# Dealing out the second layer of a three-layer block anew over the engines, and writing its steps out

## The chip, the cores and the metric

The kernel runs on one core of a Trainium2 chip. Five engines work side by side from queues of their own: TensorE (matmul), VectorE, ScalarE, GpSimd (POOL in the profile) and SyncE, which here only starts transfers. They wait for each other through semaphores. The metric is device time in microseconds for one execution, the median of several runs.

## The reference, cut to what matters

Sixteen sequences of 64 tokens with 512 features go through three layers, each added to its input: cross-attention with 512 keys, a recurrent attention, and a mixture of eight experts of which each token uses two. The second layer is what the change touches:

```python
V = x                                     # x is layernormed here
K = jnp.exp(_linear(x, Wk1, bk1))
S = jnp.cumsum(K * V, axis=1) / (jnp.cumsum(K, axis=1) + 1e-06)
Q = jax.nn.sigmoid(_linear(x, Wq1, bq1))
O_ar = S * Q
E = concat([zero, V[:, 1:, :] - O_ar[:, :-1, :]])
K2 = _ma_k_activation(_linear(concat([zero, x[:, :-1, :]]), Wk2, bk2))
O_ma = jnp.cumsum(K2 * E, axis=1) * concat([zero, _ma_q_activation(Q)[:, :-1, :]])
return _linear(O_ar + O_ma, Wproj, bproj)
...
x = x + _L0_attn_ref(_layernorm(x), ...)
x = x + _L0_ffn_ref(_layernorm(x), ...)
```

## The kernel before, in words

Tokens are rows: 1024 of them in eight tiles of 128 partitions, kept in `resid`. A product in full precision is made of three matmuls: each operand is split into a rounded part (`_hi`, written by ScalarE) and the rest (`_lo`, VectorE's subtraction at L812), and `split_matmul` (L1286 to L1288) multiplies hi by hi, hi by lo and lo by hi.

The second layer works in four steps `g` of two tiles (256 tokens), and each step in two units `u` of two feature blocks. For a step the two normalised tiles (`xn2`) are transposed by TensorE (L1416), copied twice by ScalarE (L684, L685, rounded and whole), and the rest is taken by VectorE. `unit_products` (L1419) then makes keys, queries and second keys of a unit: three products of 24 matmuls of 256 columns. `gates` (L688) on ScalarE turns them into an exponential and two tangents. On VectorE a unit's chain is `chain_front` (L1005: scan of the keys, the constant 1e-6, reciprocal), `chain_middle` (L1015: scan of key times value, product) and `chain_back` (L1023: four elementwise operations, a scan, one more). Key times value itself is GpSimd's (L482). The unit's output is rounded by ScalarE (`mixed_high`, L703), its rest taken by VectorE (`mixed_rest`, L1048). `second_output` projects both units of a step on TensorE (L1435: two tiles of twelve matmuls of 512 columns) and adds to `resid` on VectorE (L1054). Then the rows are normalised for the third layer: statistics on VectorE (L1063, L1067), the power on GpSimd (`third_norm`, L476), the normalisation on VectorE (`third_normed`, L1071), a copy into `xn3` by GpSimd (L492) for SyncE to store, and the router's logits: TensorE transposes (L1444), ScalarE copies (L711), TensorE multiplies (L1452), ScalarE copies the eight columns (L716).

Nothing plans the order: each engine has a hand-written `step(g)` (GpSimd L500, ScalarE L722, VectorE L1088, TensorE L1460), run by `steps` (L257) as step 0, a hardware loop over steps 1 and 2 with addresses from a register, and step 3. In a step g TensorE makes unit 0's products, projects step g-1, makes unit 1's products, transposes step g-1's normalised rows and step g+1's new ones, and multiplies for the router. VectorE's order in a looped step is:

```python
mixed_rest(g - 1, 1)
chain_front(g, 0); chain_middle(g, 0); chain_back(g, 0)
second_output(g - 1); second_normed(g + 1); third_stats(g - 1)
mixed_rest(g, 0); third_means(g - 1); third_normed(g - 1)
chain_front(g, 1); turned2(g + 1); chain_middle(g, 1); chain_back(g, 1)
```

The projection's bias is added to `resid` by GpSimd row by row (L505). The layer's weights come through two raw buffers; the third (`wk2`) is started once the first has been split. After step 3 the routing follows, a chain of small VectorE operations that begins at L1148 with all logits, and then the experts, whose first gather waits for the stored rows and the routing.

Of the kernel before, what the change touches and what calls it, by code (L numbers as in the profile page):

```python
# [5 lines left out]
P = 128  # L6
TOK, D, B, SEQ, KEYS = 1024, 512, 16, 64, 512
HEADS, DK = 16, 32
C = D // P
NT = TOK // P  # L10
# [20 lines left out]
LINKS = 11  # L31
# [17 lines left out]
def program(nc, x, ctxT, mask, wq, bq, wk, wv, bv, wf, bf, wq1, bq1, wk1, bk1, wk2, bk2, wproj, bproj, router,  # L49
# [5 lines left out]
    with ExitStack() as stack:  # L55
# [21 lines left out]
        meanvar2, rstd2 = sb("meanvar2", [P, NT, 2], F32), sb("rstd2", [P, NT], F32)  # L77
        stats3, meanvar3, rstd3 = sb("stats3", [P, 2, 6], F32), sb("meanvar3", [P, 2, 2], F32), sb("rstd3", [P, 2], F32)
# [48 lines left out]
        with ExitStack() as b_scope:  # L127
            def sbb(name, shape, dt):
# [8 lines left out]
            x2T_hi, x2T_lo = sbb("x2T_hi", [P, C, STEP], F32R), sbb("x2T_lo", [P, C, STEP], F32R)  # L137
            xn2 = sbb("xn2", [P, 2, D], F32)
            unit = [P, 2 * STEP]
            key_exp, query_tanh, key2_tanh, key_value, mixed_out = (  # L140
                [sbb(f"{n}{u}", unit, F32) for u in range(2)]
                for n in ("key_exp", "query_tanh", "key2_tanh", "key_value", "mixed_out"))
            key_sum, key_inv, value_sum, state, o_ar2, err, key_err, err_sum, o_ma2 = (
                sbb(n, unit, F32) for n in ("key_sum", "key_inv", "value_sum", "state", "o_ar2", "err", "key_err", "err_sum",
                                            "o_ma2"))
            o_hi, o_lo = sbb("o_hi", [P, C, STEP], F32R), sbb("o_lo", [P, C, STEP], F32R)
            carry, bproj_row = sbb("carry", unit, F32), sbb("bproj_row", [P, D], F32)
            xn3_now, x3T = sbb("xn3_now", [P, 2, D], F32), sbb("x3T", [P, 2, D], F32)
# [25 lines left out]
            turn2 = [keys1[0], queries1[0]]  # L174
            swap = [placed(b_scope, "psum", f"swap{n}", [P, 512], F32) for n in range(2)]

        with ExitStack() as c_scope:
# [32 lines left out]
            "l2_hi", "l2_lo", "wp_split", "xn3_stored", "bproj_in", "tables_made", "order_made"))  # L210
        bn2, mv2, rstd2_step, rstd2_done, xn2_done = (sem(n) for n in ("bn2", "mv2", "rstd2_step", "rstd2_done", "xn2_done"))
        bn3, mv3, rstd3_step, rstd3_done, xn3_done, xn3_kept = (
            sem(n) for n in ("bn3", "mv3", "rstd3_step", "rstd3_done", "xn3_done", "xn3_kept"))
        t2_mm, t2_hi, t2_lo, l2_mm, l2_act, kv_done, links, o_hi_done, o_lo_done = (
            sem(n) for n in ("t2_mm", "t2_hi", "t2_lo", "l2_mm", "l2_act", "kv_done", "links", "o_hi_done", "o_lo_done"))
        bproj_added, wp_mm, l2_done, col_scaled = (sem(n) for n in ("bproj_added", "wp_mm", "l2_done", "col_scaled"))
# [39 lines left out]

        def steps(engine, step):  # L257

            step(0)
            with engine.Fori(1, STEPS - 1) as g:  # L260
                step(g)
            step(STEPS - 1)
# [42 lines left out]
        def _(sp):  # L305
# [48 lines left out]
            def normed_row(i):  # L354
                sp.wait_ge(xn3_kept, i + 1)
# [33 lines left out]
        def _(pool):  # L389
# [7 lines left out]
            nc.gpsimd.memset(eps_tile[:, :], EPS).then_inc(zeros_made, 1)  # L397
            pool.wait_ge(zeros_made, 7)
# [42 lines left out]
            def second_norm(n, tiles):  # L441
                pool.wait_ge(mv2, tiles.stop)
                nc.gpsimd.tensor_scalar(rstd2[:, tiles], meanvar2[:, tiles, 1], EPS, None, ALU.add).then_inc(rstd2_step, 1)
# [32 lines left out]
            def third_norm(g):  # L476
                pool.wait_ge(mv3, g * 2 + 2)
                nc.gpsimd.tensor_tensor(rstd3[:, :], meanvar3[:, :, 1], eps_tile[:, :], ALU.add).then_inc(rstd3_step, 1)
# [3 lines left out]
            def key_times_value(g, u):  # L482
                n = g * 2 + u
                pool.wait_ge(l2_act, n * 3 + 1)
                if not at_start(g):
                    pool.wait_ge(links, (n - 1) * LINKS)
# [1127 lines left out]
```

## Time and profile before

| what | us |
|---|---|
| median of 3 runs (lowest to highest) | 1174.48 (1173.74 to 1174.91) |
| the profiled execution's own time | 1175.64 |
| its span, first to last instruction | 1173.9 |
| TensorE, VectorE, ScalarE, GpSimd busy | 1067.7, 904.1, 590.8, 172.7 |
| mean granted TensorE clock (1 is 2.4 GHz) | 0.949 |

Busy times are of one profiled execution. A busy TensorE is not TensorE at its peak: matmuls overlap, and at the lower clock the same matmul is busy for longer. Starts are counted from the first instruction of the span. Idle time of an engine matters only where that engine sets the end.

### The profile page before, as it was taken

To read this page: it belongs to the slowest core of one execution; us is meant where nothing else is said; L and a number is where in the kernel's file an instruction comes from. 1 tells how busy PE (TensorE), PEld (TensorE's weight loads), DVE (VectorE), ACT (ScalarE), POOL (GpSimd) and SP (SyncE) were. 2 spreads that over 40 slices of the span, in tenths; PEclk is the share of its full clock that TensorE was granted. 3 is DMA by queue.
4 is the path that set the end of the run, shared out by engine and by line. 5 is a ranking of instruction groups with operands and counts; after the bars stand their busy time and mean duration, and the time that the engine had idled before them with its cause. 6 is when DMAs were issued, how large, how long until landed. Compare 5 with 4: busy or idle time off the path is not lost.

```text
span 1173.9 us, 18092 instructions
## 1 busy us (share of the span) xinstructions
PE 1067.7 (91%) x5462; PEld 905.2 (77%) x5463; DVE 904.1 (77%) x1714; ACT 590.8 (50%) x1092; POOL 172.7 (15%) x181
## 2 busy tenths in 40 slices
PE   4999999999999999999968788856999999999991
PEld 3788888888888888888857688745888888888880
DVE  5599899898989989898977989956367665665644
ACT  3577666677766667766643222232245543443420
POOL 4511001111101111100103322301011110110110
PEclk9999999999999999999988888967999999999996
DMA  5210111110111111011012200236056554354106
GB/s 224 90 37 10 46 45 45 45 45 5 40 45 45 45 45 40 5 45 45 1 73 81 72 1 0 94 122 242 19 211 226 190 205 170 136 212 172 36 26 225
DMA packets 19443, 101.39 MB, mean 86 GB/s; under 512 B 3344, under 2 KB 3344, under 8 KB 12240
## 3 DMA queue, kind: packets, MB, share of 16 engines
q1 hardware_dynamic: 16288, 90.74, 21.4%
q0 software_dynamic: 3120, 10.23, 2.6%
q8 instruction: 17, 0.28, 0.1%
q14 instruction: 18, 0.15, 0.0%
HBM read 91.78 MB, written 9.18 MB: 86 GB/s over the span
## 4 chain that ended last, share of the span: by engine, by line
PE 74%; DVE 14%; issue 4%; ACT 4%; DMA 2%; POOL 0%; DVEq 0%; ACTq 0%; SPq 0%; POOLq 0%
PE proj L1286 10%; PE proj L1288 10%; PE proj L1287 10%; PE turn L1398 3%; PE gate L1286 3%; PE gate L1287 3%; PE gate L1288 3%; PE up L1288 3%; PE up L1286 3%; PE up L1287 3%; PE y_ps L1286 3%; PE y_ps L1288 3%; PE y_ps L1287 3%; PE mix L1342 3%; PE score L1388 2%
## 5 line engine op out<-in xcount | busy, mean ns | idle before, releaser
L812 DVE TENSOR_TENSOR w_lo<-w_raw,w_hi 128x2048 fp32r<-128x2048 f32 x48 | 108.4, 2289 | 44.2 <-ACT w_hi L746 38.9
L653 ACT ACTIVATE keys<-proj 64x512 fp32r<-64x512 f32 x128 | 76.0, 594 | 103.4 <-PE proj L1288 101.7
L422 POOL TENSOR_TENSOR qbd_lo<-qT,qbd_hi 32x256 fp32r<-32x256 f32 x64 | 48.8, 762 | 479.5 <-PE score L1389 458.6
L746 ACT ACTIVATE w_hi<-w_raw 128x2048 fp32r<-128x2048 f32 x48 | 90.0, 1909 | 48.2 <-PE y_ps L1288 29.3
L781 ACT ACTIVATE gate_tanh<-gate 128x512 f32<-128x512 f32 x38 | 22.8, 601 | 168.0 <-PE up L1288 168.0
L1286 PE MATMUL proj<-ctx_hi,wk_hi 128*128 128x512 f32 x256 | 101.6, 397 | 1.8 <-issue 0.8
L1286 PE MATMUL proj<-wv_hi,ctx_hi 128*128 128x512 f32 x256 | 102.7, 401 | 0.0
L1287 PE MATMUL proj<-wv_lo,ctx_hi 128*128 128x512 f32 x256 | 100.2, 391 | 0.0
L1288 PE MATMUL proj<-wv_hi,ctx_lo 128*128 128x512 f32 x256 | 100.1, 391 | 0.0
L912 DVE CUSTOM_DVE_ANT_0 soft<-score,mask_add 128x512 f32<-128x512 f32 x128 | 85.9, 688 | 18.3 <-issue 13.9
L1287 PE MATMUL proj<-ctx_lo,wk_hi 128*128 128x512 f32 x256 | 100.0, 391 | 0.0
L1288 PE MATMUL proj<-ctx_hi,wk_lo 128*128 128x512 f32 x256 | 99.9, 390 | 0.0
L658 ACT ACTIVATE soft<-soft,neg_max 128x512 f32<-128x512 f32 x128 | 92.2, 724 | 13.1 <-DVE neg_max L912 12.1
L812 DVE TENSOR_TENSOR keys<-proj,keys 64x512 fp32r<-64x512 f32 x128 | 88.2, 689 | 8.1 <-ACT keys L653 5.1
L662 ACT ACTIVATE pt_both<-turn 128x512 fp32r<-128x512 f32 x128 | 72.8, 595 | 37.2 <-PE turn L1398 36.8
L812 DVE TENSOR_TENSOR pt_both<-turn,pt_both 128x512 fp32r<-128x512 f32 x128 | 86.1, 682 | 3.0 <-ACT pt_both L662 2.0
L1219 DVE SCALAR_TENSOR_TENSOR silu<-gate_tanh,gate 128x512 f32<-128x512 f32 x38 | 26.1, 687 | 80.3 <-ACT gate_tanh L781 79.5
L1342 PE MATMUL mix<-pt_both,v_both 128*128 128x256 f32 x512 | 73.7, 290 | 2.2 <-DVE aT L947 2.2
L924 DVE TENSOR_SCALAR soft<-soft,row_inv 128x512 f32<-128x512 f32 x128 | 69.5, 543 | 4.5
L1342 PEld LDWEIGHTS mix<-pt_both,v_both 128*128 128x128 f32 x512 | 67.0, 191 | 7.7 <-DVE aT L947 2.4
L1398 PE MATMUL turn<-ident,soft 128*128 128x128 f32 x512 | 69.7, 274 | 0.0
L1398 PEld LDWEIGHTS turn<-ident,soft 128*128 128x128 f32 x512 | 60.8, 141 | 8.6 <-issue 0.2
(251 smaller groups left out, 2750.4 us busy)
## 6 DMA issues: line engine op xcount, KB each, us to landing
w_raw<-in_gate_up SPq DMA_DIRECT2D x16, 2048.0 KB, 7.8
ctx_raw<-in_ctxT SPq DMA_DIRECT2D x16, 1024.0 KB, 4.8
w_raw<-in_down SPq DMA_DIRECT2D x16, 1024.0 KB, 4.8
mask_raw<-in_mask SPq DMA_DIRECT2D x32, 128.0 KB, 2.5
w_raw<-results SPq DMA_DIRECT2D x8, 512.0 KB, 8.4
resid<-in_x SPq DMA_DIRECT2D x2, 1024.0 KB, 7.8
l_raw<-in_wk SPq DMA_DIRECT2D x2, 1024.0 KB, 6.0
normed_rows<-xn SPq DMA_DIRECT2D x8, 256.0 KB, 6.5
```

What stands on the lines that cost most here:

```text
L653: nc.scalar.activation(keys[own, j, half, :], proj[u % 2][own, :], ACT.Copy).then_inc(kv_hi, 1)
L658: nc.scalar.activation(probs[:, j % 4, :], scores[:, j % 2, :], ACT.Exp, bias=neg_max[:, j:j + 1], scale=-1.0, accum_out=row_sum[:, j:j + ...
L662: nc.scalar.activation(pt_both[:, 0, j, :, :], turn[j % 2][:, :].rearrange("p (c n) -> p c n", c=C), ACT.Copy).then_inc(pt_hi_done, 1)
L746: nc.scalar.activation(hi, raw, ACT.Copy).then_inc(piece_hi[n], 1)
L812: return nc.vector.tensor_tensor(out_lo, whole, hi.bitcast(F32), ALU.subtract)
L912: nc.vector.tensor_tensor_reduce(out=scores[:, j % 2, :], in0=score[j % 2][:, :], in1=mask_add[:, :], scale=-SCALE, scalar=3e38, op0=ALU.a ...
L924: nc.vector.tensor_scalar(probs[:, j % 4, :], probs[:, j % 4, :], row_inv[:, j:j + 1], None, ALU.mult).then_inc(p_done, 1)
L1286: pe.matmul(out_, l_hi, r_hi, start=first, stop=False)
L1287: pe.matmul(out_, l_hi, r_lo, start=False, stop=False)
L1288: return pe.matmul(out_, l_lo, r_hi, start=False, stop=last)
L1342: last = pe.matmul(mix[k % 2][:, 256 * n:256 * n + 256], v_both[:, kt, m, :, :].rearrange("p l n -> p (l n)"), pt_both[:, :, m, kt, :], st ...
L1398: last = pe.transpose(turn[j % 2][:, P * kt:P * kt + P], probs[:, j % 4, P * kt:P * kt + P], ident[:, :])
```

## The change

It touches the second layer alone. The four steps are written out, without the loop; on each engine the order is new. The normalisations go from VectorE to ScalarE as two operations each, one adding the negated mean (which GpSimd makes) and one multiplying; the third layer's rows are written into `xn3` at once and the GpSimd copies go. The constant 1e-6 is added by ScalarE. The bias of the projection is split into a rounded row and its rest and enters the accumulation of the projection as two matmuls a tile with a single row of ones. The transposed rows `x2T_hi`, `x2T_lo` have two buffers, so that TensorE makes unit 0 of step g+1 inside step g. Key times value and the unit's output have one buffer instead of two.

```diff
-LINKS = 11
+LINKS = 10
 # SyncE
-                    sp.dma_start(bproj_row[:, :], bproj.partition_broadcast(P)).then_inc(bproj_in, 16)
+                    sp.dma_start(bproj_raw, bproj.partition_broadcast(1)).then_inc(bproj_in, 16)
-                sp.wait_ge(xn3_kept, i + 1)
+                sp.wait_ge(xn3_done, i + 1)
 # GpSimd
+                nc.gpsimd.tensor_scalar(minus_mean3[:, :], meanvar3[:, :, 0], -1.0, None, ALU.mult).then_inc(mean3_done, 1)
...
+            for g in range(STEPS):
+                for u in range(2):
+                    key_times_value(g, u)
+                    if (g, u) == (0, 1):
+                        pool.wait_ge(l2_hi, 4)
+                        nc.gpsimd.tensor_tensor(flat(wp_lo), ...)
+                    if g and u == 0:
+                        third_norm(g - 1)
 # ScalarE
+            def third_normed(g, t):
...
+                nc.scalar.activation(xn3[:, i, :], resid[:, i, :], ACT.Identity, bias=minus_mean3[:, t:t + 1]).then_inc(xn3_centred, 1)
+                act.wait_ge(xn3_centred, i + 1)
+                nc.scalar.activation(xn3[:, i, :], xn3[:, i, :], ACT.Copy, scale=rstd3[:, t:t + 1]).then_inc(xn3_done, 1)
+            def key_sum_eps(g, u):
...
+                act.wait_ge(links, n * LINKS + 1)
+                nc.scalar.activation(key_sum[:, :], key_sum[:, :], ACT.Identity, bias=key_eps[:, 0:1]).then_inc(eps_added, 1)
...
+            for t in range(2):
+                second_normed(0, t)
             l2_weight(0, wk1_hi)
             for t in range(2):
                 turned2(0, t)
+            second_normed(1, 0)
             l2_weight(1, wq1_hi)
+            second_normed(1, 1)
+            gate(0, 0, 0)
+            for t in range(2):
+                turned2(1, t)
             l2_weight(2, wk2_hi)
...
+            nc.scalar.activation(bproj_hi[:, :], bproj_raw, ACT.Copy).then_inc(bproj_split, 1)
...
+            mixed_high(0, 1)
+            for g in range(1, STEPS):
+                key_sum_eps(g, 0)
+                if g < STEPS - 1:
+                    for t in range(2):
+                        turned2(g + 1, t)
+                    if g < STEPS - 2:
+                        for t in range(2):
+                            second_normed(g + 2, t)
+                gate(g, 1, 0)
+                gate(g, 1, 1)
+                mixed_high(g, 0)
+                gate(g, 1, 2)
+                third_normed(g - 1, 0)
+                key_sum_eps(g, 1)
+                third_normed(g - 1, 1)
+                if g < STEPS - 1:
+                    for k in range(3):
+                        gate(g + 1, 0, k)
+                normed_turned(g - 1)
+                router_logits(g - 1)
+                mixed_high(g, 1)
 # VectorE
+            for g in range(1, STEPS):
+                key_scan(g, 0)
+                mixed_rest(g - 1, 1)
                 chain_middle(g, 0)
+                second_output(g - 1)
                 chain_back(g, 0)
+                dve.wait_ge(l2_done, g * 2)
+                third_stats(g - 1)
+                dve.wait_ge(bn3, g * 2)
+                third_means(g - 1)
+                if g < STEPS - 1:
                     for t in range(2):
                         turned2(g + 1, t)
+                key_scan(g, 1)
+                mixed_rest(g, 0)
                 chain_middle(g, 1)
                 chain_back(g, 1)
...
-            dve.wait_ge(xn3_kept, NT)
+            dve.wait_ge(xn3_stored, 16 * NT)
 # TensorE
+            def bproj_rows(t):
+                pe.wait_ge(bproj_split, 3)
+                pe.matmul(swap[t][:, :], ones_r[:, :], bproj_hi[:, :], start=True, stop=False)
+                pe.matmul(swap[t][:, :], ones_r[:, :], bproj_lo[:, :], start=False, stop=False)
             def second_output(g):
                 pe.wait_ge(wp_split, 1)
                 pe.wait_ge(o_lo_done, g * 2 + 2)
+                if g:
+                    pe.wait_ge(lg_out, g * 2)
                 for t in range(2):
+                    bproj_rows(t)
...
+            unit_product(0, 0, 0)
+            for t in range(2):
+                turned2(1, t)
+            unit_product(0, 0, 1)
+            unit_product(0, 0, 2)
+            unit_products(0, 1)
+            unit_products(1, 0)
+            for g in range(1, STEPS):
+                second_output(g - 1)
+                if g < STEPS - 1:
+                    for t in range(2):
+                        turned2(g + 1, t)
+                unit_products(g, 1)
+                if g < STEPS - 1:
+                    unit_products(g + 1, 0)
+                normed_turned(g - 1)
+                router_logits(g - 1)
```

`key_scan` is the scan of `chain_front` alone; `chain_middle` now holds the second scan, then the reciprocal, which waits for ScalarE's constant, then the product. ScalarE in step 0 goes on, behind the bias row's copies, with the second gate of unit 0, the constant, the normalisation of step 2's rows, the third gate, the last weight's rounded part, and unit 1; it makes the gates of step 1's unit 0 and `mixed_high(0, 1)` before the loop shown. After the four steps it rounds the first expert weight as before and then normalises the last two tiles.

## Rows read from the trace of the kernel before

**Rows 1.** Stretches: us; busy (x) of PE, PEld, DVE, ACT, POOL; PEclk, DMA share, GB/s

```profile
636.40:666.00 29.60, 21.77 (x163) 21.34 (x162) 28.23 (x27) 9.11 (x18) 7.22 (x3) 0.90 0.20 71
666.00:701.70 35.70, 30.24 (x175) 28.25 (x176) 32.37 (x36) 9.35 (x22) 9.07 (x8) 0.77 0.00 1
701.70:737.40 35.70, 31.40 (x208) 30.11 (x207) 32.40 (x37) 9.63 (x23) 9.13 (x8) 0.86 0.00 0
737.40:767.20 29.80, 24.58 (x147) 22.58 (x146) 28.29 (x31) 6.66 (x17) 11.10 (x8) 0.83 0.35 124
767.20:781.40 14.20, 9.82 (x43) 8.33 (x41) 5.17 (x11) 5.14 (x6) 2.31 (x4) 0.74 0.48 185
```

**Rows 2.** Timeline of VectorE in the second looped step: start, us, instruction, [idle before, releaser]

```profile
701.70 1.23 DVE L1009 TENSOR_TENSOR_SCAN key_sum<-carry,key_exp 128x512 f32<-128x512 f32 x1
...
702.97 1.33 DVE L1011 TENSOR_SCALAR key_sum<-key_sum 128x512 f32<-128x512 f32 x1
...
704.33 3.35 DVE L1013 RECIPROCAL key_inv<-key_sum 128x512 f32<-128x512 f32 x1
...
716.17 1.00 DVE L989 TENSOR_SCALAR xn<-resid,meanvar,rstd 128x512 f32 x2 [0.39 <-DVE resid L1059]
...
720.35 1.93 DVE L1075 TENSOR_SCALAR xn_now<-resid,meanvar,rstd 128x512 f32 x2 [1.10 <-POOL rstd L480]
...
722.20 1.62 DVE L1009 TENSOR_TENSOR_SCAN key_sum<-carry,key_exp 128x512 f32<-128x512 f32 x1
...
723.86 0.65 DVE L1011 TENSOR_SCALAR key_sum<-key_sum 128x512 f32<-128x512 f32 x1
...
736.66 0.69 DVE L1050 SCALAR_TENSOR_TENSOR o_lo<-mixed_out,o_hi 128x512 fp32r<-128x512 f32 x1 [0.70 <-ACT o_hi L708]
```

**Rows 3.** Chain of waits, same step, between VectorE's statistics and its third normalisation

```profile
719.61 0.71 POOL rstd L480
```

**Rows 4.** Waits in the first looped step, TensorE: us in total, times, longest

```profile
PE swap L1286 <- DVE o_lo L1050: 4.2, 1, 4.2
...
PE swap L1449 <- DVE xn_now L1075: 3.1, 1, 3.1
```

**Rows 5.** The same view for three stretches after gaps of TensorE

```profile
634.30:637.60 3.30, 3.30 (x18) 3.30 (x17) 3.30 (x3) 0.00 (x0) 3.30 (x3) 0.50 0.03 5
666.00:671.90 5.90, 5.86 (x14) 4.60 (x15) 5.81 (x3) 1.45 (x4) 4.71 (x3) 0.50 0.00 0
722.00:733.30 11.30, 9.92 (x51) 9.78 (x52) 10.86 (x12) 3.51 (x8) 2.23 (x2) 0.55 0.00 0
```

**Rows 6.** Timeline of GpSimd, second looped step

```profile
703.98 2.73 POOL L505 TENSOR_TENSOR resid<-resid,bproj_row 128x512 f32 x2
```

**Rows 7.** ScalarE: its group with a bias column, and one rounded copy from the timeline

```profile
L591 ACT ACTIVATE qT<-proj,bq_col 128x512 f32<-128x512 f32 x8 | 5.5, 687 | 11.5 <-PE proj L1288 11.4
...
736.00 0.64 ACT L708 ACTIVATE o_hi<-mixed_out 128x512 fp32r<-128x512 f32 x1 [7.98 <-DVE mixed_out L1045]
```

**Rows 8.** Timeline of TensorE in the looped steps

```profile
689.31 1.85 PE L1456 MATMUL swap<-router_sb,x3T 128*128 128x8 f32 x16
...
704.70 0.40 PE L1286 MATMUL swap<-wp_hi,o_hi 128*128 128x512 f32 x1
...
710.17 0.28 PE L1286 MATMUL keys<-x2T_hi,wk_hi 128*128 128x256 f32 x1
...
713.04 0.28 PE L1286 MATMUL queries<-x2T_hi,wq_hi 128*128 128x256 f32 x1
...
721.88 1.11 PE L1449 MATMUL swap<-ident,xn_now 128*128 128x128 f32 x8 [2.92 <-DVE xn_now L1075]
```

**Rows 9.** Timelines of ScalarE and VectorE ahead of step 0

```profile
629.35 1.92 ACT L678 ACTIVATE wk_hi<-l_raw 128x2048 fp32r<-128x2048 f32 x1 [3.93 <-DMA l_raw<-in_wk]
...
633.57 2.93 DVE L989 TENSOR_SCALAR xn<-resid,meanvar,rstd 128x512 f32<-128x512 f32 x2
```

**Rows 10.** Timeline of VectorE at the end of the layer

```profile
775.06 1.00 DVE L1075 TENSOR_SCALAR xn_now<-resid,meanvar,rstd 128x512 f32<-128x512 f32 x2 [1.09 <-POOL rstd L480]
```

More of the change, by code:

```diff
@@ L255, in attention_batches @@
             batch(B - 1, 1, tile=None)
[L257 to L262, printed above, removed]
         def expert_tiles(engine, tile, tail):
@@ new lines, in gate @@
+            def gate(g, u, k):
+                n = g * 2 + u
+                ps, to, func, bias, scale = ((keys1[u], key_exp[u], ACT.Exp, bk1_col, 1.0),
+                                             (queries1[u], query_tanh[u], ACT.Tanh, bq1_col, 0.5),
+                                             (keys2[u], key2_tanh[u], ACT.Tanh, bk2_col, 0.5 * K2_SCALE))[k]
+                if g:
+                    act.wait_ge(links, (n - 1) * LINKS)
+                act.wait_ge(l2_mm, n * 3 + k + 1)
+                for c in range(2):
+                    cols = slice(STEP * c, STEP * c + STEP)
+                    done = nc.scalar.activation(to[:, cols], ps[:, cols], func, scale=scale,
+                                                bias=bias[:, 2 * u + c:2 * u + c + 1])
+                done.then_inc(l2_act, 1)
@@ L979, in _ @@
             attended_rest(NT - 1)
-            def second_normed(g):
-                dve.wait_ge(rstd2_done, 1)
-                if isinstance(g, int) and g == STEPS - 1:
-                    dve.wait_ge(rstd2_done, 2)
-                if not at_start(g):
-                    dve.wait_ge(t2_mm, g * 2)
-                for t in range(2):
-                    i = bass.ds(g * 2 + t, 1)
-                    nc.vector.tensor_scalar(xn2[:, t, :], row(resid, g * 2 + t),
-                                            meanvar2[:, i, 0:1].rearrange("p a b -> p (a b)"), rstd2[:, i],
-                                            ALU.subtract, ALU.mult).then_inc(xn2_done, 1)
             def turned2(g, t):
@@ L1128, in _ @@
             third_means(STEPS - 1)
-            third_normed(STEPS - 1)
             done = [0]
@@ new lines, in unit_product @@
+            def unit_product(g, u, k):
+                n = g * 2 + u
+                if k == 0:
+                    pe.wait_ge(t2_lo, g * 2 + 2)
+                    if g:
+                        pe.wait_ge(l2_act, (n - 1) * 3)
+                    if g >= 2 and u == 0:
+                        pe.wait_ge(t2_hi, g * 4 + 4)
+                if g == 0:
+                    pe.wait_ge(l2_lo, k + 1)
+                ps, hi, lo = ((keys1[u], wk1_hi, wk1_lo), (queries1[u], wq1_hi, wq1_lo), (keys2[u], wk2_hi, wk2_lo))[k]
+                for m in range(2):
+                    e = slice(P * (2 * u + m), P * (2 * u + m) + P)
+                    for c in range(C):
+                        last = split_matmul(ps[:, STEP * m:STEP * m + STEP], hi[:, c, e], lo[:, c, e],
+                                            x2T_hi[g % 2][:, c, :], x2T_lo[g % 2][:, c, :], c == 0, c == C - 1)
+                last.then_inc(l2_mm, 1)
@@ L1448, in normed_turned @@
                     for c in range(C):
-                        last = pe.transpose(swap[t][:, P * c:P * c + P], xn3_now[:, t, P * c:P * c + P], ident[:, :])
+                        last = pe.transpose(swap[t][:, P * c:P * c + P], xn3[:, g * 2 + t, P * c:P * c + P], ident[:, :])
                     last.then_inc(x3t_mm, 1)
@@ L1475, in _ @@
             pe.wait_ge(o_done, NT)
-            steps(pe, step)
+            unit_product(0, 0, 0)
+            for t in range(2):
+                turned2(1, t)
+            unit_product(0, 0, 1)
[5 more added lines that the diff above has]
+                if g < STEPS - 1:
+                    for t in range(2):
+                        turned2(g + 1, t)
[4 more added lines that the diff above has]
+                router_logits(g - 1)
             pe.wait_ge(lg_out, NT - 2)
```

259 lines of the change are left out of this document (101 added, 158 removed).

## The prediction

> **What bounds the kernel now.** I read the stretches first. The second layer fills 613 to 781 us of the span, and [rows 1] cut it at the key scans: step 0 takes 29.6 us, the two looped steps 35.7 each, the last 29.8, the end up to the first routing operation 14.2. In a looped step VectorE is busy for 32.4 of 35.7 us, ScalarE for 9.6, GpSimd for 9.1; TensorE shows 31.4 at a granted clock of 0.86, and its busy time counts slow matmuls in full. So VectorE is the engine without air. Next its timeline [rows 2]: two scans, two reciprocals of 3.35, two normalisations, two additions of a constant, and only three real waits: 0.39, 1.10 (for GpSimd's power) and 0.70 (for ScalarE's rounded copy). The chain of waits [rows 3] agrees: between VectorE's statistics and its normalisation it passes through GpSimd. The waits view [rows 4] shows the other side: TensorE stands 4.2 us for the rounding rest before the output projection and 3.1 for the normalised rows. Last, [rows 5] show what such gaps cost: after them the granted clock is 0.50, which is the 1.2 GHz level, for 3.3, 5.9 or (nearly all of) 11.3 us. At half speed a stretch loses half its length: 1.65, 2.95, 5.65.
>
> **VectorE's side.** Per looped step the change takes off it: the additions, 1.33 + 0.65 = 2.0; the second normalisation with its wait, 1.00 + 0.39 = 1.4; the third with its wait, 1.93 + 1.10 = 3.0; the wait for the rounded copy, 0.70, since the next key scan now stands ahead of it; and the stretching of a scan beside GpSimd's copies (1.62 against 1.23), 0.4 [rows 2]. Together 7.5: VectorE's own work would be 28.2 of 35.7. GpSimd loses the bias additions (2.73 a step, [rows 6]) and the row copies and gains a negation of two columns, which lies between nothing and the power's 0.71 [rows 3]; I put it at 0.2, hidden beside VectorE except at the end.
>
> **What ScalarE gets.** Each normalised tile becomes two dependent operations. The trace has no such operation; the nearest are a copy from SBUF, 0.64, and 128x512 with a bias column, 0.69 [rows 7]. I take 0.69, so 1.4 a tile where VectorE needed 0.5 (1.00 for two). A full step gains ten such operations, 6.9, on 9.6: 16.5 of about 31, so ScalarE has room, but its order matters. The constant's addition of the second unit stands behind the third normalisation of one tile, and that behind a gate that waits for TensorE's last product of the unit: I put it 1.2 late for the reciprocal. In the first unit it is hidden by the rounding rest and a scan (0.69 + 1.23). The Trainium skill's "ScalarE: Activation LUTs", section "Rules for kernel authors", says the reverse of this move: adds and multiplies go to VectorE. The rows agree for one operation (1.4 against 0.5); by the rule the sum would be a loss of 0.9 a tile, if ScalarE's time counted.
>
> **TensorE's side.** The second step's transposes and both units of products now stand between an output projection and the next, so TensorE closes a loop of its own: projection, transposes, two units, transposes of the normalised rows, router, then ScalarE's logits copy and rounded copy (which stands behind it in order), VectorE's rest, the next projection. At full clock [rows 8]: 24 projection matmuls took 710.17 - 704.70 = 5.47, so 0.228 each. The bias rows by TensorE add four matmuls with one row of weights; the trace has none, the bounds are a transpose (1.11 / 8 = 0.14) and 0.228, and I take 0.228 because 512 columns stream through: 28 x 0.228 = 6.4. A product of a unit is 713.04 - 710.17 = 2.87, six are 17.2. Sixteen transposes at 0.11 to 0.14 are 2.0, the router 1.85. ScalarE's copy of turned rows and its rounded copy are 0.64 each [rows 7], VectorE's rest 0.69 [rows 2]. Sum 29.4; the logits copy is smaller than a copy and lies within the rounding. This exceeds 28.2: TensorE's loop becomes the bound, and VectorE waits in it for the projection (its scan, reciprocal and product, 1.23 + 3.35 + 0.69 = 5.3, cover 6.4 to 8.0 only in part). What the clock takes comes on top. The gap from the router to the next projection is 1.6 to 2 us, followed by dense matmuls; nearest is the stretch of 3.3 [rows 5], 1.65 lost. Ends: nothing, and 5.65.
>
> **The sum, stage by stage.** *Start and step 0.* The first key scan waits for the third weight's rest. VectorE's 2.93 normalisation, stretched by GpSimd, falls away behind it [rows 9]; but that weight, on ScalarE from 629.35 today, now waits behind four copies, up to 0.64 each and overlapping, some 2 later. Net 1.0 earlier. Then a unit takes scan, rest, scan, reciprocal and the rest of the chain (six products of 0.69 with 0.03 between, one scan 1.23: 5.6), 1.23 + 0.69 + 1.23 + 3.35 + 5.6 = 12.1; two are 24.2, the bias row's rest adds 0.69, GpSimd's weight rest beside the scans 0.5: 25.4 against 29.6 [rows 1]. Gain 5.2. *Step 1.* At the first key scan TensorE has seven products left, 7 x 2.87 = 20.1, about 22 with a slow start; the rests are ready after 25.4 + 1.23 + 0.69 = 27.3. That gap of 5 is like today's 4.2 [rows 4], so I take the 5.9 stretch: 29.4 + 2.95 = 32.4 against 35.7, gain 3.3. *Step 2.* 29.4 + 1.65 = 31.1, gain 4.6. *Step 3.* It had no second normalisation and no new transposes and took 29.8. VectorE's work is 28.2 less two rests (1.2), 27.0; with the projection late by 2.6 and about 0.7 each for the constant and the rounded copy it is 31.0: a loss of 1.2. *End.* The last normalisation goes from 1.00 [rows 10] to four ScalarE operations, 2.8, of which 0.5 hides beside the first tile's transposes; the negation adds 0.2, bias rows and late logits before the projection 0.6. Loss 2.1. Sum: 5.2 + 3.3 + 4.6 - 1.2 - 2.1 = 9.8.
>
> At nothing stand: the negated means of the second layer (known before TensorE ends the first); the bias row's copies on ScalarE (it waits there for the key scan; uncovered, 0.64 each); the single buffers for key times value and mixed output, whose waits name work half a unit old; VectorE's wait for the stored rows instead of the copied ones, covered by the routing; SP's stores, which only come earlier. The experts follow the routing and shift whole.
>
> The profiled execution took 1175.64 around its span of 1173.9, the median of the runs is 1174.48: 1.16 less, so I predict 1174.48 - 9.8 = 1164.7.
>
> **Rivals.** (A) is this forecast; with a long slow stretch in one step it is 4.0 worse (5.65 - 1.65): 1168.7; with none in steps 2 and 3, 3.3 better: 1161.4. (B) The clock holds everywhere. For: the 3.1 gap for normalised rows goes. Against: a gap of 1.6 to 2 stays ahead of each projection. It saves 2.95 + 1.65 + 1.65 = 6.25 at most, 1158.5 to 1161.4. (C) The clock stays low for 11.3 us in steps 2 and 3, as today between 722 and 733.3 [rows 5]: 8.0 worse, gain 1.8: 1172.7, give or take 1.5. Against: today's long stretch has two gaps in it. (D) Slower: ScalarE's queue becomes the wait. TensorE reaches the transposes of the normalised rows and finds them in ScalarE's queue, behind a gate that its own product released; it stands as now, 3.1 [rows 4], and then runs 11.3 us slowly: 29.4 + 3.1 + 5.65 = 38.2. That is 2.5 worse in each of steps 1 and 2, 8.4 in step 3, 2.1 at the end, against 5.2 gained: 1174.48 + 10.3 = 1184.8. It decides once TensorE's stand and half its slow time exceed 35.7 - 29.4 = 6.3 a step. Against: between that gate and the transposes lie three products, 8.6, for 3.5 of ScalarE's work. The Trainium skill's rule above speaks for it. (E) Something outside, such as the weights or stored rows, sets the routing's end, and all stays at 1174.5; [rows 1] show the DMA share at 0.00 in the looped steps, so this is faint.
>
> **Chances.** A 0.60, B 0.15, C 0.13, D 0.07, E 0.05. A difference within 0.2% (2.3 us) can't be told from none here. Faster: A, B and 0.08 of C, 0.83; same: 0.05 of C and E, 0.10; slower: D, 0.07. The range runs from the middle of B to C: 1160.0 to 1172.0.
>
> **What would show it.** Right: no VectorE normalisation or constant in the second layer; key scans some 32.4 and 31.1 apart; the next projection 1.6 to 2 after the router, and a low clock at its start; VectorE waiting about 2 for the projection's second tile and 1 for the constant; an end of about 16. Wrong: TensorE idle before the transposes of normalised rows (D); slow stretches over 6 us in steps 2 and 3 (C); steps nearer 28.5 (B); or a first expert tile that doesn't move with the routing (E).

## The result, and the profile after

The changed kernel took 1170.81 us (median of 8 runs, 1169.65 to 1172.88) where the kernel before took 1174.28 beside it (8 runs, 1173.54 to 1175.35): a ratio of 0.9971, 95% interval 0.9960 to 0.9982, so 3.5 us faster. The forecast was 9.8 us faster, 1164.7. The time lies in the range (1160.0 to 1172.0), but of the gain only about a third came. In a second comparison (with the last experiments below) the ratio was 1.0002, 0.9987 to 1.0016: what the change gains is near the smallest difference that can be measured here. All ratios are formed from every run of both kernels, not from the two medians.

The profiled execution was the longest of the eight, 1172.88 around a span of 1170.9; its time is 2.8 below that of the one before. I cut it as [rows 1] cut the kernel before, from key scan to key scan; the columns are the same:

```profile
636.25:665.04 28.79, 20.42 (x168) 20.22 (x168) 28.16 (x23) 11.75 (x22) 7.75 (x3) 0.95 0.20 73
665.04:698.05 33.01, 30.50 (x204) 27.45 (x204) 27.00 (x31) 15.84 (x31) 5.22 (x5) 0.89 0.00 1
698.05:731.55 33.50, 31.18 (x206) 27.71 (x205) 27.00 (x31) 13.35 (x28) 5.21 (x5) 0.90 0.00 1
731.55:763.82 32.27, 26.51 (x134) 21.76 (x133) 25.78 (x29) 9.93 (x21) 3.60 (x4) 0.80 0.32 114
763.82:780.41 16.59, 10.82 (x45) 8.76 (x44) 3.69 (x8) 7.79 (x10) 1.09 (x3) 0.71 0.42 158
```

VectorE's busy time in a middle step fell from 32.4 to 27.0 (forecast 28.2 of work), ScalarE's rose from 9.6 to 13.4 and 15.8 (forecast 16.5), and the steps are 33.0 and 33.5 long. So VectorE is idle for 6 us in each of them, and it waits for something. Against the forecast, stage by stage ("start" runs from VectorE's first rest of the first layer's projection, `aT_lo`, to the first key scan; the end is 14.14 before when cut at the same instructions):

| stage | before | forecast | after | gain forecast | gain measured |
|---|---|---|---|---|---|
| start | 21.78 | 20.8 | 21.01 | 1.0 | 0.77 |
| step 0 | 29.60 | 25.4 | 28.79 | 4.2 | 0.81 |
| step 1 | 35.68 | 32.4 | 33.01 | 3.3 | 2.67 |
| step 2 | 35.69 | 31.1 | 33.50 | 4.6 | 2.19 |
| step 3 | 29.83 | 31.0 | 32.27 | -1.2 | -2.44 |
| end | 14.14 | 16.3 | 16.59 | -2.1 | -2.45 |
| sum | | | | 9.8 | 1.55 |

Two stages hold most of what is missing: step 0 (3.4) and step 2 (2.4). The profiled pair lies 1.55 apart in the layer. The rest of its difference lies outside: the stretch ahead of the layer was 0.6 longer than before and the one from the routing on 2.05 shorter (392.54 and 390.49). Such differences are no gain of this change: from the routing on it was 389.87 in e4 below, which is the kernel before without its loop, and between 389.6 and 392.5 over all profiled executions.

**Step 0.** VectorE's timeline in the first unit (start, us, instruction):

```profile
644.70 1.66 DVE L1063 SCALAR_TENSOR_TENSOR key_err<-key_tanh,err 128x504 f32<-128x504 f32 x1
646.40 5.52 DVE L1066 TENSOR_TENSOR_SCAN value_sum<-carry,key_err 128x512 f32<-128x512 f32 x1
```

and GpSimd's in the same stretch:

```profile
644.36 1.47 POOL L492 TENSOR_TENSOR key_value<-key_exp,x2T 128x512 f32<-128x512 f32 x1 [11.17 <-ACT key_exp L712]
645.79 5.05 POOL L502 TENSOR_TENSOR wp_lo<-l_raw,wp_hi 128x2048 fp32r<-128x2048 f32 x1
```

A scan that takes 1.22 elsewhere took 5.52: it began 0.6 behind GpSimd's rest of the projection weight and ended 1.1 after that. The product before it took 1.66 instead of 0.68. No wait appears in any list, since a stretched instruction counts as busy. That is how the trace has it; the Trainium skill's "SBUF — State Buffer", section "SBUF: two separate sides", states a rule that fits: VectorE with two inputs from SBUF and GpSimd share a pair of ports, and whichever starts first holds it for its whole instruction. By it the scan stands until the rest is done at 650.84 and then needs its 1.22, which makes 652.06; the trace has 651.92.

The kernel before had the same rest of the weight, at another place, and its trace shows both sides of this (GpSimd, then VectorE): the reciprocal beside it kept its 3.35, and the scan behind that, with two inputs, took 2.22 for 1.22.

```profile
652.75 4.70 POOL L511 TENSOR_TENSOR wp_lo<-l_raw,wp_hi 128x2048 fp32r<-128x2048 f32 x1 [9.29 <-ACT wp_hi L678]
653.04 3.35 DVE L1013 RECIPROCAL key_inv<-key_sum 128x512 f32<-128x512 f32 x1
656.31 2.22 DVE L1019 TENSOR_TENSOR_SCAN value_sum<-carry,key_value 128x512 f32<-128x512 f32 x1
```

**Steps 1 and 2.** TensorE's timeline at the projection in step 2:

```profile
699.95 0.76 PE L1455 MATMUL swap<-bproj_hi,ones_r 1*128 1x512 f32 x1 [1.71 <-DVE o_lo L1078]
...
706.49 0.50 PE L1455 MATMUL swap<-bproj_hi,ones_r 1*128 1x512 f32 x1
706.83 0.38 PE L1456 MATMUL swap<-bproj_lo,ones_r 1*128 1x512 f32 x1
707.14 0.50 PE L1298 MATMUL swap<-wp_hi,o_hi 128*128 128x512 f32 x1
707.48 0.39 PE L1299 MATMUL swap<-wp_lo,o_hi 128*128 128x512 f32 x1
...
710.00 0.60 PE L1428 MATMUL keys<-ident,xn 128*128 128x128 f32 x4
```

Read the starts, not the durations: the first bias row to the transposes is 710.00 - 699.95 = 10.05, where I had 6.4 and 1.65 for the clock. The windows show the clock, in the projection of step 1 (first line) and of step 2 (last three columns: granted clock, DMA share, GB/s):

```profile
666.90:672.20 5.30, 5.25 (x12) 3.77 (x13) 5.01 (x3) 0.18 (x1) 0.00 (x0) 0.50 0.00 0
699.90:705.80 5.90, 5.85 (x13) 4.26 (x14) 5.02 (x3) 0.19 (x1) 0.00 (x0) 0.50 0.01 3
705.80:706.40 0.60, 0.60 (x2) 0.04 (x1) 0.00 (x0) 0.00 (x0) 0.00 (x0) 0.50 0.00 0
706.60:707.00 0.40, 0.40 (x2) 0.18 (x2) 0.40 (x1) 0.00 (x0) 0.00 (x0) 1.00 0.00 0
```

In step 1 the 1.2 GHz level lasted 5.3 us; in step 2 it lasted 6.5, after a gap of only 1.71. At full clock such a projection takes 7.1 (e3 below), so in step 2 the clock took 10.05 - 7.1 = 2.95 and not 1.65. At full speed the two one-row matmuls took 707.14 - 706.49 = 0.65, 0.33 each, and the full matmul behind them 0.34 instead of 0.23: four rows cost about 1.5 where I had 0.91. The projections start at 666.95, 699.95 and 733.45: TensorE's loop, 33.0 and 33.5, is the step. The waits (engine, tile, releaser: us in total, times, longest; from 662 to 770, so with step 3 and part of the end) say who pays. In the kernel before, VectorE waited for the projection in none of the steps, so the first line is new:

```profile
DVE resid L1086 <- PE swap L1300: 15.8, 8, 3.4
...
DVE value_sum L1043 <- POOL key_value L492: 4.6, 3, 2.1
```

VectorE's idle time is no reserve, though. The next projection needs VectorE's chain of the second unit as well as TensorE's loop, since ScalarE's rounded copy `o_hi` waits for the end of that chain and stands in order behind the logits copy. In step 2 the two arrive almost together (VectorE, then ScalarE):

```profile
730.94 0.69 DVE L1073 SCALAR_TENSOR_TENSOR mixed_out<-o_ma,o_ar 128x512 f32<-128x512 f32 x1
731.78 0.18 ACT L732 ACTIVATE logits<-swap 128x8 f32<-128x8 f32 x1 [0.72 <-PE swap L1482]
731.85 0.62 ACT L721 ACTIVATE o_hi<-mixed_out 128x512 fp32r<-128x512 f32 x1
```

VectorE's chain ends at 730.94 + 0.69 = 731.63, and TensorE's router lets the logits copy start at 731.78. In step 1 they lie as close (698.13 and 698.28). So TensorE's loop sets the step, but only by 0.15 us, and the projection lies on both paths.

**Step 3 and the end.** TensorE stands for ScalarE's two normalised tiles, which had no wait like it in steps 1 and 2:

```profile
753.35 0.66 PE L1475 MATMUL swap<-ident,xn 128*128 128x128 f32 x4 [2.47 <-ACT xn L694]
755.33 1.12 PE L1475 MATMUL swap<-ident,xn 128*128 128x128 f32 x4 [1.32 <-ACT xn L694]
```

ScalarE's own timeline shows why, with the price of its new operations (the second tile's two follow):

```profile
751.82 0.72 ACT L692 ACTIVATE xn<-resid,minus_mean 128x512 f32<-128x512 f32 x1
752.58 0.72 ACT L694 ACTIVATE xn<-xn,rstd 128x512 f32<-128x512 f32 x1
753.20 0.71 ACT L700 ACTIVATE key_sum<-key_sum,key_eps 128x512 f32<-128x512 f32 x1
```

### The profile page after: what moved, and what is told of

Read it like the earlier page. It is cut to its first block, busy times and chain, and to the rows that moved or that the text cites. A ratio compares the mean times of both kernels' runs of the same rounds, so it can differ in the third digit from the quotient of the medians.

```text
span 1170.9 us, 18020 instructions
## 1 busy us (share of the span) xinstructions
PE 1066.6 (91%) x5478; PEld 898.7 (77%) x5479; DVE 888.1 (76%) x1691; ACT 617.2 (53%) x1134; POOL 154.3 (13%) x172
## 4 chain that ended last, share of the span: by engine, by line
PE 81%; DVE 8%; ACT 4%; issue 4%; DMA 1%; POOL 0%; DVEq 0%; ACTq 0%; SPq 0%; POOLq 0%
PE proj L1298 10%; PE proj L1300 10%; PE proj L1299 10%; PE turn L1410 3%; PE gate L1298 3%; PE gate L1299 3%; PE gate L1300 3%; PE up L1300 3%; PE up L1299 3%; PE up L1298 3%; PE y_ps L1298 3%; PE y_ps L1300 3%; PE y_ps L1299 3%; PE mix L1354 3%; PE score L1400 2%
```

## The experiments

My theory from these rows: two terms of the sum were too small, GpSimd's weight rest beside the scan in step 0, and the projection with its bias rows in TensorE's loop. Rivals: the clock alone; ScalarE's and GpSimd's queue in the second unit; the writing out. Each experiment starts from the changed kernel unless it says otherwise. The first four ran on one chip (before: 1173.26 median), the next four on a second (1172.69), the last four together on a third (1173.6).

**e1: the weight's rest later,** beside the second unit's reciprocal.

```diff
                     if (g, u) == (0, 1):
                         pool.wait_ge(l2_hi, 4)
+                        pool.wait_ge(links, LINKS + 2)
```

> One wait added to the changed kernel: GpSimd takes the rest of the projection weight (5.05 us) only once the second scan of step 0's unit 1 is done, so that it runs beside the reciprocal instead of beside the scan of unit 0's errors. Theory 1 (GpSimd's large subtraction stretches VectorE's scans, 5.52 instead of 1.22, and VectorE alone bounds step 0): that scan is back at 1.2 and step 0 takes 24 to 25 us instead of 28.7; the whole gains 3.5 to 5 us on the changed kernel. Rival (the stretch is hidden, because the next step waits for TensorE or its clock): step 0 is shorter, step 1 longer by as much, the whole within 1 us.

1172.04 us, ratio 0.9985 (0.9976 to 0.9994). The scan was back at 1.22 and step 0 at 26.70, not the 24 to 25 expected. VectorE and GpSimd:

```profile
651.07 3.33 DVE L1046 RECIPROCAL key_inv<-key_sum 128x512 f32<-128x512 f32 x1
654.43 2.04 DVE L1048 TENSOR_TENSOR state<-value_sum,key_inv 128x512 f32<-128x512 f32 x1
```

```profile
651.30 4.63 POOL L503 TENSOR_TENSOR wp_lo<-l_raw,wp_hi 128x2048 fp32r<-128x2048 f32 x1 [6.24 <-DVE value_sum L1044]
```

The reciprocal, with one input, kept its 3.33 beside the rest; only the product behind it, with two, was stretched (2.04 for 0.69). But the layer as a whole got no shorter: step 3 was 33.81 and the end 18.73, with the last projection taking 11.68 at a granted clock of 0.58. So the mechanism was seen, and its worth was not.

**e2: no bias rows.** This kernel leaves the projection's bias out: `bproj_rows(t)` goes in both places, and the first weight matmul starts the sum.

```diff
-                    bproj_rows(t)
...
-                        last = split_matmul(..., False, c == C - 1)
+                        last = split_matmul(..., c == 0, c == C - 1)
```

> The changed kernel without the bias rows on TensorE; it leaves the projection's bias out of the result. Theory 2 (the two one-row matmuls of a tile cost more than 0.228 each, about 0.33 at full and 0.55 at half clock, and lie on the loop that bounds steps 1 to 3): the projection's first tile is 1.1 shorter, the second 0.65, steps 1 and 2 are shorter by 1 to 1.7 each, the whole gains 3 to 5 us. Rival (VectorE's own chain bounds the steps): steps unchanged within 0.4, the whole gains under 1 us.

1164.18 us, ratio 0.9927 (0.9913 to 0.9941). Steps 1 to 3: 31.72, 31.28, 30.79. TensorE in step 2:

```profile
696.18 0.77 PE L1298 MATMUL swap<-wp_hi,o_hi 128*128 128x512 f32 x1 [1.56 <-DVE o_lo L1078]
...
703.95 0.60 PE L1428 MATMUL keys<-ident,xn 128*128 128x128 f32 x4
```

The projection took 7.77 against 10.05, and the step fell by 2.2; steps 1 and 3 fell by 1.3 and 1.5. In step 2, 1.5 is the rows' work at full clock, and the rest goes with a shorter slow stretch: 4.6 us at the low level (to 700.8), where the changed kernel had 6.5.

**e3: TensorE kept busy** ahead of the projection, with matmuls into a spare buffer.

```diff
             for g in range(1, STEPS):
+                filler(g, 36 if g == 1 else 8)
                 second_output(g - 1)
```

> The changed kernel with idle matmuls on TensorE (results not used) ahead of each projection in the loop: 36 of 512 columns ahead of the first, 8 ahead of the second and third, so that it has no gap there. Theory 3 (the gap of 1.7 us brings the clock to half for 3.7 to 5.9 us, and the slow projection holds VectorE for 3 to 4.5 us a step): granted clock 1.0 in the projections, each over in about 7 us instead of 8.6 to 10, steps 1 and 2 shorter by 2 to 3 each, step 3 by 1 to 2, the whole gains 5 to 7. Rival (the clock follows something else, such as the router's narrow matmuls): the slow stretch stays or only moves, the whole within 1 us or slower.

Both projections then ran at full clock (first and second row), but in step 2 the filler itself ran at the low level (third):

```profile
665.98:673.06 7.08, 7.08 (x28) 5.05 (x29) 5.57 (x4) 0.13 (x1) 0.00 (x0) 1.00 0.00 0
698.16:705.30 7.14, 7.14 (x29) 5.12 (x29) 4.01 (x3) 0.00 (x0) 0.00 (x0) 0.99 0.00 0
694.65:698.22 3.57, 3.57 (x11) 2.33 (x10) 3.57 (x5) 1.42 (x3) 0.00 (x0) 0.53 0.00 0
```

7.1 us is the price of a projection with its bias rows at full speed: 0.7 over my 6.4. Step 1 came to 30.53, step 2 to 32.24. The profiled execution, 1168.06, lay within 0.01 of the fastest of 12; the median is 1170.6, ratio 0.9978 (0.9966 to 0.9990), far from the 5 to 7 us expected. A filler buys the clock and pays with time in TensorE's loop; as a gain over the changed kernel it isn't established.

**e4: the kernel before, only written out** (no hardware loop).

```diff
-            step(0)
-            with engine.Fori(1, STEPS - 1) as g:
+            for g in range(STEPS):
                 step(g)
-            step(STEPS - 1)
```

> The kernel before with its four steps written out and nothing else changed. Theory 4 (addresses from a register cost VectorE about 0.4 ahead of the second normalisation and 0.3 in each unit's chain): the two middle steps take 34.5 to 35 instead of 35.7, the whole gains 1 to 2 us on the kernel before. Rival (nothing of it is on the path): within 0.5 us.

1171.97 us, ratio 0.9987 (0.9978 to 0.9996): the looped steps went from 35.7 to 35.05, 1.3 together. So writing out alone gave the kernel before 1.3, which is not in my sum. How much of it is in the changed kernel's 3.5, where the steps wait for the projection, no run separates.

**e5: the bias rows early,** ahead of TensorE's wait for the rounding rest instead of behind it, in the steps (shown) and at the end.

```diff
             def second_output(g):
-                pe.wait_ge(wp_split, 1)
-                pe.wait_ge(o_lo_done, g * 2 + 2)
                 if g:
...
                     bproj_rows(t)
+                pe.wait_ge(wp_split, 1)
+                pe.wait_ge(o_lo_done, g * 2 + 2)
+                for t in range(2):
```

> The changed kernel with the four bias matmuls of a step moved ahead of TensorE's wait for the rounding rest, so that they run in the gap between the router and the projection. Theory 2 (they cost what leaving them out gave back, 5 to 6 us, only because they stand behind that wait): nearly the same gain as without them, steps 1 to 3 near 31.5, 31 and 31, the whole 4 to 6 us under the changed kernel. Rival (what they cost is their time on TensorE wherever they stand, or the changes of weights around them): gain under 2 us.

1166.99 us, ratio 0.9955 (0.9937 to 0.9973), the steps 31.34, 30.69, 30.85. The steps are as short as without the rows (31.72, 31.28, 30.79): ahead of the wait the four matmuls cost them nothing. At the end there is no such gap: the rows ran there from 752.97 to 754.96 at the low clock with the projection waiting behind them, and the end was 17.23, against 15.03 without them.

**e6: e5, and the weight's rest early,** in the first unit behind the value scan; ScalarE's rounding of that weight goes up for it.

```diff
-                    if (g, u) == (0, 1):
+                    if (g, u) == (0, 0):
                         pool.wait_ge(l2_hi, 4)
+                        pool.wait_ge(links, 2)
...
             gate(0, 0, 1)
+            l2_weight(3, wp_hi)
             key_sum_eps(0, 0)
```

> The kernel with the early bias rows, and the projection weight taken earlier in step 0: ScalarE rounds it ahead of the constant of unit 0, where it had stood idle for 2.2 us, and GpSimd takes the rest behind the first scan of values, beside the reciprocal. Theory 1 (GpSimd's subtraction stretches VectorE's elementwise operations and scans, not the reciprocal): step 0 takes 25 to 26 us (28.8 in the changed kernel, 26.7 with the late rest), the whole 2 to 3.5 us under the kernel with early bias rows. Rival (as for the late rest: the gain is lost again in the later clock): within 1 us of it.

1163.89 us, ratio 0.9926 (0.9906 to 0.9946). Step 0: 25.75, within 0.4 of the forecast's 25.4, though with other terms (see below).

**e7: e6, with the last step's third normalisation on VectorE again.**

```diff
-            for t in range(2):
-                third_normed(STEPS - 1, t)
...
+            dve.wait_ge(rstd3_done, STEPS)
+            for t in range(2):
+                i = (STEPS - 1) * 2 + t
+                nc.vector.tensor_scalar(xn3[:, i, :], resid[:, i, :], meanvar3[:, t, 0:1], rstd3[:, t:t + 1],
+                                        ALU.subtract, ALU.mult).then_inc(xn3_done, 1)
```

> As the one before, with the last step's two rows normalised by VectorE in one operation each instead of ScalarE's four. Theory 5 (the end is 2.4 longer by ScalarE's four operations of 0.72): the end from the last rounding rest to the routing is 1.5 to 2 us shorter, the whole 1 to 2 us less. Rival (TensorE's transposes and router set the end): under 0.5.

1161.87 us, ratio 0.9909 (0.9888 to 0.9929): the fastest, 2.0 below e6, whose interval overlaps. The end fell from 17.26 to 15.54. VectorE and, released by it, TensorE:

```profile
763.32 1.00 DVE L1144 TENSOR_SCALAR xn<-resid,meanvar,rstd 128x512 f32<-128x512 f32 x2 [1.29 <-POOL rstd L485]
```

```profile
763.93 1.97 PE L1480 MATMUL swap<-ident,xn 128*128 128x128 f32 x8 [4.22 <-DVE xn L1144]
```

Both tiles cost VectorE 1.00, where ScalarE needs four operations of 0.7 each.

**e8: e6, with the second unit's product and constant ahead** of the normalisation's scale (GpSimd) and first tile (ScalarE).

```diff
-                    if g and u == 0:
+                    if g and u == 1:
                         third_norm(g - 1)
...
-                third_normed(g - 1, 0)
                 key_sum_eps(g, 1)
+                third_normed(g - 1, 0)
```

> As the kernel with the earlier weight, with GpSimd making key times value of unit 1 ahead of the third layer's power, and ScalarE adding the constant of unit 1 ahead of the third normalisation. Theory 6 (VectorE's wait of 1.2 us for the values in unit 1 of steps 1 and 2, and of 2.1 in step 3, is on the path): steps 1 and 2 are 0.8 to 1.4 shorter, step 3 1.5 to 2, the whole 2 to 4 us less. Rival (TensorE's loop bounds the steps): steps 1 and 2 unchanged within 0.3, only step 3 shorter, the whole 1 us less.

1164.9 us, ratio 0.9933 (0.9913 to 0.9954), the same as e6. VectorE's value scan in the second unit lost its waits (1.2, 1.2 and 2.1 in the changed kernel), yet steps 1 and 2 stayed at 31.43 and 30.75. The reason is the one of step 0. GpSimd's product, no longer behind the normalisation's scale, now ran beside a two-input instruction of VectorE (step 2, GpSimd, then VectorE):

```profile
705.26 1.29 POOL L492 TENSOR_TENSOR key_value<-key_exp,x2T 128x512 f32<-128x512 f32 x1 [19.46 <-DVE o_ma L1069]
705.27 1.83 DVE L1074 SCALAR_TENSOR_TENSOR mixed_out<-o_ma,o_ar 128x512 f32<-128x512 f32 x1
```

That instruction, 0.69 elsewhere, lost 1.14, and the product behind the reciprocal, which met GpSimd's next one at 715.89, took 1.21 and lost 0.52. The waits taken away were 1.23 for GpSimd and 0.17 for the constant. From the second addition of the projection to the next key scan VectorE needed 21.43, in e6 21.35. So e8 changed a wait into stretching and doesn't test whether that wait cost anything in steps 1 and 2; only the 0.15 us by which TensorE's loop is the later of the two speaks against it. In step 3 a wait of 2.1 went for a stretch of 1.0, and the step fell to 29.63; the end rose to 19.11 and took it back.

**The two terms crossed, on one chip.** After e1 it was open whether the rest's cost is swallowed by TensorE's loop, and the ratios of the changed kernel (0.9971) and of e5 (0.9955) lay closer than their stages. So four kernels ran together: the changed one (f1), with only e6's second edit (f2), with only e5's (f3), with both (f4).

> The changed kernel itself, to stand on one chip beside the three next ones. All theories expect a ratio of about 0.997, 1170 to 1171 us if the kernel before is at 1174: step 0 near 28.8 us, steps 1 to 3 near 33, 33.5 and 32.3, the end near 16.6.

> Of the two edits of the earlier run (weight's rest early, bias rows early) only the first. If the rest beside VectorE's error scan is a cost of step 0 by itself, step 0 falls from 28.8 to about 25.8 and the time by about 3.0 us against the changed kernel on the same chip. Rival: TensorE's loop swallows it, because the first projection then starts at the same time; step 1 would grow by what step 0 loses and the time would stay within 1 us, as it did when the rest was moved to a later place.

> Only the second edit. If the four one-row matmuls lie on the path of TensorE's loop in steps 1 to 3, the steps are near 31.3, 30.7 and 30.9 again and the time is 4 to 6 us under the changed kernel on the same chip. Rival: most of that was the clock's luck in one profiled execution, and the gain is under 2.5 us, as the ratios of the two separate calls would have it (0.9971 and 0.9955).

> Both edits. If the two costs are separate, the gain over the changed kernel is the sum of the two single gains, within 1 us; if one swallows the other, it is clearly less.

| kernel | start | steps 0 to 3 | end | median (range) | ratio |
|---|---|---|---|---|---|
| f1 changed | 20.37 | 28.77, 33.05, 33.52, 32.27 | 16.66 | 1172.44 (1170.55 to 1176.21) | 1.0002 (0.9987 to 1.0016) |
| f2 rest early | 21.69 | 25.79, 32.99, 33.46, 32.23 | 16.64 | 1171.27 (1167.59 to 1174.32) | 0.9989 (0.9977 to 1.0001) |
| f3 rows early | 21.65 | 28.70, 31.72, 31.65, 30.82 | 16.86 | 1167.22 (1166.31 to 1168.94) | 0.9954 (0.9938 to 0.9970) |
| f4 both | 20.92 | 25.75, 31.36, 30.69, 30.81 | 17.20 | 1163.53 (1162.56 to 1164.56) | 0.9923 (0.9908 to 0.9938) |

The stages answer clearly. f1 repeats the first profile of the changed kernel within 0.1 in every stage but the start (20.37 for 21.01). The rest early takes 3.0 off step 0 and nothing comes back in step 1: in the trace it is a cost by itself, against the rival. f2's VectorE has the rest beside the reciprocal, unharmed, and the scan at its own length (1.22 at 645.46). The product behind the reciprocal is stretched, and so is the one ahead of the scan, by GpSimd's own product:

```profile
636.86 3.31 DVE L1046 RECIPROCAL key_inv<-key_sum 128x512 f32<-128x512 f32 x1
640.21 2.01 DVE L1048 TENSOR_TENSOR state<-value_sum,key_inv 128x512 f32<-128x512 f32 x1
...
643.77 1.66 DVE L1064 SCALAR_TENSOR_TENSOR key_err<-key_tanh,err 128x504 f32<-128x504 f32 x1
```

f3, where the rest stood as in the changed kernel, shows that the victim isn't the scan as such. There the scan had ended 1.0 us before the rest began, and the products behind it were held, with the same step of 28.7 (VectorE, then GpSimd):

```profile
642.85 1.23 DVE L1066 TENSOR_TENSOR_SCAN value_sum<-carry,key_err 128x512 f32<-128x512 f32 x1
644.11 1.59 DVE L1068 SCALAR_TENSOR_TENSOR o_ma<-query_tanh,value_sum 128x504 f32<-128x504 f32 x1
645.73 4.97 DVE L1073 SCALAR_TENSOR_TENSOR mixed_out<-o_ma,o_ar 128x512 f32<-128x512 f32 x1
650.63 1.21 DVE L1037 TENSOR_TENSOR_SCAN key_sum<-carry,key_exp 128x512 f32<-128x512 f32 x1
...
662.38 1.22 DVE L1037 TENSOR_TENSOR_SCAN key_sum<-carry,key_exp 128x512 f32<-128x512 f32 x1
```

```profile
645.12 5.04 POOL L502 TENSOR_TENSOR wp_lo<-l_raw,wp_hi 128x2048 fp32r<-128x2048 f32 x1
```

The rows early take 1.3, 1.9 and 1.45 off steps 1 to 3. From step 0 to the end f2 is 3.16 shorter than f1, f3 4.52 and f4 8.46, so in the trace the two add up within 0.8. The medians: 1.2, 5.2 and 8.9. The second fits; for the rest alone they show 1.2 with overlapping intervals, and the sum of singles, 6.4, is 2.5 short of both, against what I expected. With the rows early the rest's price is clear in the medians too: f4 is 3.7 under f3, e6 3.1 under e5. f1 and f2 scatter over 5.7 and 6.7 us from run to run, f3 and f4 over 2.6 and 2.0. Where the longer runs of the first two lose their time stays open, since the profiled executions were 1171.8 and 1167.59, below their medians.

## Why the prediction was right or wrong

**The bound: right, by a hair.** VectorE's removed work came off (27.0 busy, forecast 28.2), TensorE's loop took its place as the bound, and the next projection started 1.71 behind its gap (forecast 1.6 to 2). The loop apart from the projection is 33.50 - 10.05 = 23.45; my terms for it, 29.4 - 6.4 = 23.0, were 0.45 short. What I didn't see is that VectorE's chain behind the projection is as long as TensorE's within 0.15: I had compared the sums of the two engines, 28.2 and 29.4, and not the paths from one projection to the next.

**The step that failed first: "GpSimd's weight rest beside the scans 0.5".** I took that from a scan stretched from 1.23 to 1.62 [rows 2] and did not ask what GpSimd's much longer instruction, 4.6 us and more, does to whichever two-input VectorE instruction it meets, though the scan of 2.22 beside the same instruction stood in the trace before. It was 4.3 on the scan, and the product before it lost 1.0 to GpSimd's own product: 5.3 in all. In f2, where the rest lies beside a reciprocal, which does not mind, it costs 1.3 (2.01 for 0.69 on the next product) and GpSimd's product 1.0 (1.66). So the place of the rest is worth the 3.0 by which f2's step 0 is shorter, of the 3.4 that step 0 lacks. The error of 5.3 - 0.5 = 4.8 shows as 3.4 only because the rest of the term was 1.4 too long: a unit without stretching is 662.38 - 650.63 = 11.75 in f3, not 12.1, and the bias row's rest stood in the place of an output's rest that I had counted already (0.7).

**The second: the projection in TensorE's loop, 6.4 and 1.65.** The bias rows cost 0.33 each and slow the matmul behind (7.1 at full speed in e3, not 6.4). I had put my upper bound at a full matmul, 0.228, and one-row matmuls cost more. The clock: I took the 3.3 stretch of [rows 5] for step 2, and it was 6.5, or 2.95 lost for 1.65. The gap ahead was 1.7, so a short gap didn't make a short slow stretch; behind the same gap in step 3 it was 3.6. The two together are 2.0 of the 2.4 that step 2 is over, and the loop's 0.45 is the rest. In step 1 I was within 0.6, partly by luck: TensorE stood for 10.1 us ahead of the projection, twice what I had, and yet the slow stretch behind was shorter, 5.3 for 5.9, which hid part of what the bias rows cost. I also left the rows behind the wait without asking whether they could stand ahead of it; f3 against f1 puts the price of the place at 4.5 us in the trace and 5.2 in the medians.

**Step 3 and the end: the mechanism right, too small.** VectorE's wait for the projection was 3.1 (forecast 2.6), for the rounded copy 0.69 (0.7), but its value scan stood 2.1 for GpSimd, where I had 0.7 for ScalarE's constant. GpSimd computes the normalisation's scale ahead of that product. -2.4 for -1.2. The end came as forecast, 16.59 for 16.3, and e7 shows the cause named, ScalarE's four operations, for 1.7 of the 2.45 lost.

**The constant "1.2 late": wrong engine.** The reciprocal waited 0.2 for the constant; the scan ahead of it waited 1.2 for GpSimd. Whether either cost anything in steps 1 and 2 is not shown, as e8 put stretches of the same length in their place.

**Rivals.** D's mechanism (TensorE waiting in ScalarE's queue, 3.1) did occur, 2.47 + 1.32, but in step 3 alone, where no unit of products lies between; steps 1 and 2 had the cover I named. There it cost a long slow stretch too: the granted clock was 0.50 from 755 to 764. B fell with the low clock at every projection. C's sign, slow stretches over 6 us in steps 2 and 3, did appear (6.5, and the 9 us just named), but C fell too: neither reached its 11.3, and step 2 lost 2.95 by the clock and not 5.65. That the time lies within the range is owed to its upper end, which was put there for C: the two terms that failed were no part of it. E fell: routing began anywhere from 768.88 (f4) to 781.36 (before), and the rest of the kernel took 391.7 and 392.5 behind it. With both costs taken out (f4) the ratio is 0.9923, 9.0 us under the kernel before where 9.8 was forecast. The rule that I weighed, by which adds and multiplies go to VectorE (the Trainium skill's "ScalarE: Activation LUTs", section "Rules for kernel authors"), holds where VectorE has air and ScalarE's chain is on the path: at the end (e7, 1.7 in the stage). In the middle steps each such operation cost ScalarE 0.70 to 0.74, and TensorE stood for none of them there; no run puts them back on VectorE in those steps, so the rule is not tested there.

## What to carry to other kernels

When work is dealt out anew, check for each long GpSimd instruction which VectorE instruction it now lies beside: here it did nothing to a reciprocal and held a two-input scan or product for over 4 us, and no wait list shows it. When the bound moves to TensorE, price the small matmuls too, and put those that need none of the late data into the gap ahead of the wait: the same four matmuls cost 1.3 to 2.2 us a step behind it and next to nothing ahead of it. When a wait is moved away, look whether the instructions behind it got longer, as in e8. And move work back where its cover ends: the last step had other neighbours than the middle ones.

## What the runs showed of the hardware that was not expected

- VectorE beside GpSimd's 128x2048 subtraction: a two-input scan of 1.22 took 5.52 (changed kernel), a two-input product of 0.69 took 4.97 (f3), a reciprocal its usual 3.33 (e1, f2).
- A matmul with one row of weights and 512 columns took 0.33 at full clock, against 0.23 with 128 rows, and the full matmul behind it 0.34.
- After gaps of 1.71 us the granted clock was 0.50 for 6.5 us in step 2 and for 3.6 in step 3, with the same instructions ahead; two executions in separate comparisons (the changed kernel and f1) gave the same steps within 0.05.
- Taking a wait of VectorE for GpSimd away (e8) gained nothing in steps 1 and 2: GpSimd's product of 1.29 us then held a two-input VectorE instruction for 1.14 longer.
